# Thin products by rows, a split third norm and an alternating order in a Koopman attention and FFN block

**Trace summary.** The page is one execution under the profiler, slowest core; times in us unless marked ns, Lnnn a source line. Parts: engine busy times, 40 slices in busy tenths (PEclk is TensorE's granted clock), DMA queues, the critical chain, the costliest instruction groups (busy, mean ns, idle before and its releaser), DMA issues.

```text
span 1020.2 us, 35682 instructions
## 1 busy us (share of the span) xinstructions
PE 850.8 (83%) x15626; PEld 591.8 (58%) x15626; DVE 617.3 (61%) x1294; ACT 478.2 (47%) x940; POOL 270.3 (26%) x314
## 2 busy tenths in 40 slices
PE   5979999689988999777779867788598688968996
PEld 2545555455555565566567555566576566756765
DVE  2222297399980999994082673998967501166664
ACT  2844444245445453433333354665344344547675
POOL 7999300101000100001001112554110210234544
PEclk9989999789989999767777778999677878879998
DMA  9433312653455627755344464322543544112210
GB/s 308 154 121 124 103 63 82 155 155 130 106 141 157 161 71 179 202 148 118 88 89 104 123 159 112 94 68 78 116 99 77 149 90 109 58 56 74 74 53 26
DMA packets 214297, 116.60 MB, mean 114 GB/s; under 512 B 149184, under 2 KB 200768, under 8 KB 213120
## 3 DMA queue, kind: packets, MB, share of 16 engines
q1 hardware_dynamic: 208672, 93.10, 35.5%
q0 software_dynamic: 5472, 21.24, 6.5%
HBM read 61.22 MB, written 53.08 MB: 112 GB/s over the span
## 4 chain that ended last, share of the span: by engine, by line
PE 52%; issue 14%; DVE 7%; DMA 7%; ACT 4%; POOL 3%; SPq 3%; POOLq 0%; DVEq 0%; ACTq 0%
PE psum L1146 11%; PE psum L1299 7%; PE psum L1259 4%; PE psum L1272 4%; PE psum L1168 3%; PE psum L1371 3%; PE psum L1224 3%; PE psum L1284 3%; DMA schur_mem<-lead_d 2%; PE psum L1361 2%; PE psum L1337 2%; PE psum L1198 2%; PE psum L1246 2%; PE psum L1211 2%; POOL hsplit L718 2%
## 5 line engine op out<-in xcount | busy, mean ns | idle before, releaser
L1146 PE MATMUL psum<-wkv,xhat 128*128 128x512 f32 x512 | 243.4, 626 | 10.1 <-ACT xhat L788 10.1
L1018 DVE SCALAR_TENSOR_TENSOR outer<-sweep_mem,rd 128x992 f32<-128x992 f32 (+30 forms) x248 | 191.6, 773 | 8.7
L1024 DVE TENSOR_TENSOR sweep_mem<-sweep_mem,outer 128x992 f32<-128x992 f32 (+30 forms) x248 | 180.8, 729 | 8.6
L1146 PEld LDWEIGHTS psum<-wkv,xhat 128*128 128x128 f32 x512 | 98.0, 199 | 124.0 <-issue 114.5
L796 ACT COPY kv<-psum 128x512 f32<-128x512 f32 x128 | 74.9, 585 | 131.4 <-PE psum L1146 131.3
L718 POOL TENSOR_TENSOR hsplit<-ht,hsplit 128x512 f16<-128x512 f32 x64 | 76.8, 1201 | 195.7 <-ACT hsplit L908 195.6
L903 ACT ACTIVATE ht<-psum,b1c,alpha 128x128 f32<-128x128 f32 x256 | 96.4, 460 | 41.8 <-PE psum L1361 41.7
L1371 PE MATMUL psum<-s2t,hsplit 128*128 128x256 f16 x512 | 66.9, 288 | 2.8 <-POOL hsplit L718 2.8
L1168 PE MATMUL psum<-kv 128*64 128x128 f32 x1024 | 64.7, 280 | 0.0
L1361 PEld LDWEIGHTS psum<-y3t,s1t 128*128 128x128 f16 x1024 | 57.4, 98 | 12.5 <-issue 11.5
L1361 PE MATMUL psum<-y3t,s1t 128*128 128x128 f16 x1024 | 62.7, 220 | 0.7 <-issue 0.7
(11 more groups left out here) (126 smaller groups left out, 1344.8 us busy)
## 6 DMA issues: line engine op xcount, KB each, us to landing
gc_d<-gc SPq DMA_DIRECT2D x32, 512.0 KB, 3.3
schur_mem<-gc_d SPq DMA_DIRECT2D x32, 384.0 KB, 5.1
f_d<-fac SPq DMA_DIRECT2D x16, 512.0 KB, 3.4
fl<-f_d SPq DMA_DIRECT2D x32, 256.0 KB, 2.7
sv_d<-sv SPq DMA_DIRECT2D x16, 384.0 KB, 3.7
lead_d<-sweep_mem POOLq DMA_DIRECT2D x4, 1024.0 KB, 5.2
schur_mem<-lead_d SPq DMA_DIRECT2D x32, 128.0 KB, 5.0
r_d<-pt SPq DMA_DIRECT2D x16, 256.0 KB, 2.8
```

Of the source, the lines that this page charges most:

```text
L1018: V.scalar_tensor_tensor(out=tile, in0=a[:, t, t + 1:HALF].unsqueeze(2).broadcast_to([P, m, HALF]), scalar=rd[:, t:t + 1], in1=a[:, t, t + ...
L1024: V.tensor_tensor(rest, rest, tile, ALU.subtract).then_inc(swept, 1)
L1146: ins = mm(dst[:], xnt[:, c, t], wkv[:, n, t, BANK * half:BANK * (half + 1)], start=t == 0, stop=t == KT - 1)
```

**Timings so far.**

| | before |
|---|---|
| time, median of 2 | 1015.5 us (1013.4 to 1017.59) |
| profiled execution, its own time | 1022.02 us |
| its span | 1020.2 us |
| mean granted TensorE clock | 0.873 |
| TensorE matmul busy | 850.8 us, 83% |
| VectorE busy | 617.3 us, 61% |
| ScalarE busy | 478.2 us, 47% |
| GpSimd busy | 270.3 us, 26% |
| chain that ended last | PE 52%, issue 14%, DVE 7%, DMA 7%, ACT 4%, POOL 3% |

**Reference program.**

```python
x = x + ska_block(layernorm(x))     # N_HEADS 16, HEAD_DIM 64, CHUNK 128, RANK 8
x = x + ffn(layernorm(x))           # D 256, H 1024

def ska_block(x, ...):
    xn = layernorm(x) * g + b
    q, k, v = xn @ Wq, xn @ Wk, xn @ Wv
    # for every head, chunk after chunk, S starts at 0:
    #   G = K.T @ K + 1e-4 * I ;  W = solve(G, K.T @ V)
    #   U = I[:, :8] ; twice: U = qr(W @ U).Q
    #   S = 0.9 * S + U @ (U.T @ W) ;  o = 0.125 * (Q @ S)
    return x + o @ Wo

def ffn(x):                         # bw = mean|w| * sign(w)
    return gelu(x @ bw1.T + b1) @ bw2.T + b2
```

**Modification.**

- Y is computed with the 8 wanted columns as the stationary operand and 64 columns moving, so that its result lies in rows; ScalarE copies it into a new tile `thin`, TensorE transposes it (the new step YT), and ScalarE spreads it into y2. The part of Z that gave zt goes the same way, with the new step ZT. Wo is loaded with its rows in another order.
- The first norm's residual (a subtract and multiply, and an add) moves from GpSimd to VectorE.
- The third norm is transposed whole in fp32; ScalarE casts the high part from PSUM and VectorE subtracts for the low part.
- plan() alternates small and large steps where both can start, prefers the solve streams to the main one from chunk 22 on, and has new weights and load times, among them the start of VectorE (75 for 50) and the loads (7.5, 7.5, 6 and 5 for 6, 6, 5 and 4).

Left out of the diff below: the sharing of mprod's memory with outer (two waits), the semaphores, the calls of the new steps and the smaller changes of times in plan().

```diff
@@ -37,19 +37,22 @@
-BANKS = dict(T=1, KA=1, KB=1, VA=1, VB=1, G=2, FT=2, FB=1, QT=1, SP=1, SX=1, SV=2, S=1, U=2, W=2, Y=1, Z=2, BQ=1, BO=1,
+BANKS = dict(T=1, KA=1, KB=1, VA=1, VB=1, G=2, FT=2, FB=1, QT=1, SP=1, SX=1, SV=2, S=1, U=2, W=2, Y=2, YT=1, Z=2, ZT=1, BQ=1, BO=1,
              NB=1, AU=1, AT=1, Y3=1, HID=2, OUT=1)
-PE_WEIGHT = dict(T=.3, KA=1.7, KB=1.7, VA=1.7, VB=1.7, G=1.85, FT=.9, FB=.5, QT=.9, SP=1.15, SX=1.35, SV=1.5, S=.7, U=1.05,
-                 W=1.05, Y=1.0, Z=.95, BQ=1.8, BO=1.8, NB=.5, AU=.9, AT=.95, Y3=.4, HID=1.9, OUT=1.8)
+PE_WEIGHT = dict(T=.31, KA=1.72, KB=1.72, VA=1.72, VB=1.72, G=1.9, FT=.93, FB=.45, QT=1.25, SP=1.25, SX=1.3, SV=1.46, S=.75, U=1.1,
+                 W=1.1, Y=.8, YT=.45, Z=1.2, ZT=.45, BQ=1.87, BO=1.87, NB=.57, AU=.95, AT=.95, Y3=.35, HID=1.87, OUT=1.85)
 ACT_WEIGHT = dict(T=.95, KA=.65, KB=.65, VA=.65, VB=.65, G=1.1, FT=1.1, FB=.4, QT=.65, SP=.65, SX=2.4, SV=.95, S=.45, U=2.1,
-                  W=1.1, Y=.7, Z=.95, BQ=.65, BO=.65, NB=.45, Y3=.65, GE0=2.2, GE1=2.2)
-DVE_WEIGHT = dict(AU=.75, AT=1.3, X3=1.3, OUT=.9)
+                  W=1.1, Y=.9, YT=1.0, Z=1.2, ZT=1.0, BQ=.65, BO=.65, NB=.45, Y3=.45, GE0=2.2, GE1=2.2)
+DVE_WEIGHT = dict(AU=.75, AT=1.4, X3=.45, Y3=.5, OUT=.95)
 POOL_WEIGHT = dict(LO0=1.25, LO1=1.25)
+
+SMALL = ("SP", "SX", "SV", "S", "U", "W", "Y", "YT", "Z", "ZT", "NB", "Y3")
 FFN_PIECES = 11
 QUERIES_FROM = 16
-PE_START, DVE_START = 11.0, 50.0
-LOAD = dict(LC=6.0, LS=6.0, LU=5.0, LF=4.0)
+PE_START, DVE_START = 10.0, 75.0
+MIX_FROM = 22
+LOAD = dict(LC=7.5, LS=7.5, LU=6.0, LF=5.0)
...
+                    Y=[("W", 2 * c + 1)] if step == "Y" else [], YT=[("Y", c)], Z=[("YT", c)], BQ=[("YT", c)], ZT=[("Z", c)], BO=[("ZT", c)],
...
         return dict(LC=[("SP", c - 1), ("SV", c - 2)], SP=[("SX", c - 2)], SX=[("SV", c - 1)], LS=[("U", c - 1)], LU=[("W", 2 * c - 1)],
...
@@ -218,7 +224,7 @@
     schur = [every("LC", "SP", "SX", "SV", part=slice(n, None, 2)) for n in range(2)]
     loads = [every("LS"), every("LU")]
     lead = [(step, 2 * e + n) if step == "W" else (step, e) for e in range(NCH // 2) for step, n in (("S", 0), ("U", 0), ("W", 0), ("W", 1))]
-    tail = every("Y", "Z", "BQ", "BO")
+    tail = every("Y", "YT", "Z", "BQ", "ZT", "BO")
     turn = []
     for r in range(-4, turns + 3):
...
@@ -241,26 +247,28 @@
             put(*stream.pop(0))
     streams = loads + schur + [main, tail, lead, turn]
+    mixed = loads + schur + [tail, lead, main, turn]
+
+    def pause():
+        now["pe"] += .25
+        advance_dve()
+        for b in small_done:
+            at["small", b] = small_done[b]
+
+    last = "T"
     while any(streams):
         for stream in streams:
             settle(stream)
-        heads = [stream for stream in streams if stream and stream[0][0] in BANKS]
-        if not heads:
-            now["pe"] += .25
-            advance_dve()
-            for b in small_done:
-                at["small", b] = small_done[b]
+        mix = not main or main[0][1] >= MIX_FROM
+        able = [stream for stream in (mixed if mix else streams) if stream and stream[0][0] in BANKS
+                and can_start(*stream[0]) <= now["pe"] + .25]
+        if not able:
+            pause()
             continue
-        starts = [can_start(*stream[0]) for stream in heads]
-        first = min(starts)
-        if first > now["pe"] + .25:
-            now["pe"] += .25
-            advance_dve()
-            for b in small_done:
-                at["small", b] = small_done[b]
-            continue
-        k = next(i for i, t in enumerate(starts) if t <= now["pe"] + .25)
-        put(*heads[k].pop(0))
+        large = [stream for stream in able if stream[0][0] not in SMALL]
+        stream = large[0] if last in SMALL and large else able[0]
+        last = stream[0][0]
+        put(*stream.pop(0))
     return order, sweep_order, where, before
...
                 if g:
-                    pool.wait_ge(hat_done, FIRST[g])
-                nc.gpsimd.tensor_tensor(rstd[:, 0:size], spread[:, n, 0:size], half_neg[:, 0:size], ALU.pow
-                                        ).then_inc(rstd_ready, 1)
-                if g:
-                    pool.wait_ge(hat1_done, FIRST[g])
-                nc.gpsimd.tensor_scalar(first[:, 0, 0:size], mv[:, n, 0:size, 1], LN_EPS, None, ALU.add
-                                        ).then_inc(first_ready, 1)
-                pool.wait_ge(first_ready, 2 * g + 1)
-                nc.gpsimd.tensor_tensor(first[:, 1, 0:size], first[:, 0, 0:size], half_neg[:, 0:size], ALU.pow
-                                        ).then_inc(first_ready, 1)
-                pool.wait_ge(x_loaded[n], 16 * (g // 2 + 1))
-                pool.wait_ge(first_ready, 2 * g + 2)
-                if g >= 2:
-                    pool.wait_ge(res_stored[n], 16 * (g // 2))
-                for k in range(size):
-                    nc.gpsimd.tensor_scalar(lng[:, n, k], xg[:, n, k], mv[:, n, k, 0:1], first[:, 1, k:k + 1],
-                                            ALU.subtract, ALU.mult).then_inc(hat1_done, 1)
-                pool.wait_ge(hat1_done, FIRST[g] + size)
-                nc.gpsimd.tensor_tensor(lng[:, n, 0:size], lng[:, n, 0:size], xg[:, n, 0:size], ALU.add).then_inc(res_ready, 1)
+                    pool.wait_ge(res_ready, g)
+                for m in range(2):
+                    nc.gpsimd.tensor_tensor(rstd[:, m, 0:size], spread[:, m, 0:size], half_neg[:, 0:size], ALU.pow
+                                            ).then_inc(rstd_ready, 1)
                 pool.wait_ge(res_ready, g + 1)
-                pool.wait_ge(hat_done, FIRST[g] + size)
                 if g + 2 < len(GROUPS):
                     load_x(g + 2)
...
@@ -852,29 +847,49 @@
                     act.wait_ge(*is_filled("Z", c // 2 - 1))
                 nc.scalar.copy(ww[:, c % 2].rearrange("p k n -> p (k n)"), place("W", c)).then_inc(drain("W", c), 1)
+            def basis_rows(e):
+                act.wait_ge(*is_filled("Y", e))
+                if e:
+                    act.wait_ge(*is_filled("ZT", e - 1))
+                else:
+                    act.wait_ge(cleared, 5)
+                thin_rows("Y", e)
+
+            def thin_rows(step, e):
+                src = pieces(place(step, e), BANK)[:, :, 0:4 * HD].rearrange("p b (c n e) -> p c b n e", c=2, n=2)
+                for c in range(2):
+                    dst = thin[:, c].rearrange("p (n b e) -> p b n e", n=2, b=2)
+                    ins = nc.scalar.copy(dst, src[:, c])
+                ins.then_inc(drain(step, e), 1)
+
             def basis(e):
-                act.wait_ge(*is_filled("Y", e))
+                act.wait_ge(*is_filled("YT", e))
                 if e:
                     act.wait_ge(*is_filled("BQ", e - 1))
                 else:
-                    act.wait_ge(cleared, 4)
-                src = place("Y", e)[:, 0:2 * PAIRS * RANK].rearrange("p (k n r) -> p k n r", n=2, r=RANK)
-                dst = y2[:].rearrange("p (k g r) -> p k g r", g=2 * QUADS, r=RANK)
+                    act.wait_ge(cleared, 5)
+                turned_rows("YT", e, y2)
+
+            def turned_rows(step, e, thin_columns):
+                src = place(step, e).rearrange("p (c n q r) -> p c n q r", c=2, n=2, q=QUADS)[:, :, :, :, 0:RANK]
+                dst = thin_columns[:].rearrange("p (c q n u r) -> p c n q u r", c=2, q=QUADS, n=2, u=QUADS)
                 for a in range(2):
-                    ins = nc.scalar.copy(dst[side(a), :, a::6], src[side(a)])
-                ins.then_inc(drain("Y", e), 1)
+                    for n in range(2):
+                        ins = nc.scalar.copy(dst[side(a), :, n, :, 2 * n + a], src[side(a), :, n])
+                ins.then_inc(drain(step, e), 1)
             def products(e):
                 act.wait_ge(*is_filled("Z", e))
                 wait(act, ms_stored, 16 * e)
                 nc.scalar.copy(ms[:].rearrange("p c n -> p (c n)"), place("Z", e)[:, DM:DM + HD])
+                act.wait_ge(*is_filled("YT", e))
+                thin_rows("Z", e)
+
+            def product_columns(e):
+                act.wait_ge(*is_filled("ZT", e))
                 if e:
                     act.wait_ge(*is_filled("BO", e - 1))
-                src = pieces(place("Z", e), BANK)[:, :, 0:PAIRS * RANK].rearrange("p n (k r) -> p k n r", r=RANK)
-                dst = zt[:].rearrange("p (k g r) -> p k g r", g=2 * QUADS, r=RANK)
-                for a in range(2):
-                    ins = nc.scalar.copy(dst[side(a), :, a::7 - 2 * a], src[side(a)])
-                ins.then_inc(drain("Z", e), 1)
+                turned_rows("ZT", e, zt)
             def factors(step, e, n):
                 act.wait_ge(*is_filled(step, e))
...
@@ -891,7 +906,7 @@
                 act.wait_ge(*is_filled("Y3", r))
                 if r:
                     act.wait_ge(*is_filled("HID", r - 1))
-                nc.scalar.copy(y3t[:].rearrange("p a t r -> p (a t r)"), place("Y3", r)).then_inc(drain("Y3", r), 1)
```

(148 more changed lines are left out.)

22 lines of the change are left out of this document (11 added, 11 removed).

**Predicted.** The prediction took TensorE, busy for 83% of the span, to bound the kernel. Its terms summed as 1015.5 - 12 - 10 - 15 - 5 + 5 + 5, about 984 us, with a range of 955 to 1018.

**After the run.** The kernel now needs 6.6% less time.

| | before | after |
|---|---|---|
| time, median | 1014.04 us (10 runs) | 945.67 us (11 runs, 942.09 to 952.85) |
| ratio to before | 1 | 0.934, 95% interval 0.9305 to 0.9374 |
| profiled execution, its own time | 1022.02 us | 952.85 us |
| span | 1020.2 us | 950.9 us |
| mean granted TensorE clock | 0.873 | 0.931 |

The span is 69.3 us shorter: TensorE is busy for 48.1 us less and idle for 21.2 us less (169.4 to 148.2 us). Executions of one kernel differ by 1% and more, so a few us between two profiles show little.

A forecast was written before the change was run, and what follows sets the result against it.

The forecast's parts named there:

- The residual on VectorE falls in idle time and should cost nothing.: First norm: its residual, moved to VectorE, was to fit into idle time there and add nothing to the sum.
- Net 12 us less: Thin products Y and Z, 400 to 900 us: 38 us saved by the rows form, 26 us added by new transposes.
- longer chains: A cost set against the gains: 5 us added to the forecast time for the longer chains.
- 10 us less: Third norm: less VectorE work ahead of the transposes, against TensorE's 24.7 us wait for x3split; 10 us saved.
- 15 us: 400 to 600 us: projections mixed with solve steps raise the clock from 0.74 to 0.82, saving some 15 us busy time.
- 5 us: Loads planned later, bearing on TensorE's waits for lead_d (30.5 us) and sv_d (12.2 us); 5 us saved.
- The fear of a late last sweep: Delayed projections move the last sweeps back 20 to 30 us: 5 us allowed; at worst near 1030 us (over 2% slower: 0.10).

**Why the direction was right and the size wrong.**

The forecast was 984 us with a range of 955 to 1018; the change took the kernel from 1014.0 to 945.7 us, a ratio of 0.934. Of the 68 us, 18 to 20 are the move of the residual from GpSimd to VectorE, and 49 the cheaper thin products, the new norm and the new plan together. The forecast had nothing for the move, 17 us for the products and the norm, 15 us for the plan. The step that failed is the first: the move alone takes the kernel before to 994.4 us, 20 us less, and putting it back alone takes the kernel after to 964.1 us, 18 more. It is the one part that is worth the same at both ends.

The others brought 49 us, where 32 were forecast, and they can't be divided into prices of their own. With the residual on VectorE in all of them, the medians are:

| | old times in plan() | new times |
|---|---|---|
| old products and norm | 994.4 us | 962.4 us |
| new products and norm | 962.8 us | 949.1 us |
| the same, with the alternation and the mixing | 945.6 us | 945.7 us |

Either the cheaper work or the new times bring 32 us alone, and both bring 45. By the ratios to the kernel before it is 28 us, 35 us and 42 us. So the cheaper work is worth 32 us or 13, the times 32 or 14, and the alternation with the mixing 17, nothing clear of noise (3) or, in the kernel before, 20: it depends on what is in already. (The weights of the unchanged steps in plan() are new only in the last column's second and third row.)

**"The residual on VectorE falls in idle time and should cost nothing."** True of VectorE, and the wrong question: what counted was the engine it left. GpSimd was busy for 47.2 us of the 50 from 50 to 100 us, and two things stood behind it there. TensorE waited for the normalized rows, whose power GpSimd takes between two residuals, so that the Gram matrices of the first sequence were complete 8 us later (copied out at 103.2 us before, 94.9 after). And the first sweep could load them only when the last residual was stored, 6 us later still, since the residuals and the sweep share memory. Off GpSimd, the first sweep started at 105 instead of 120 us. Put back into the changed kernel, the residual alone cost 18 us (964.1 us), and the last of the eight sweeps started 13.7 us later, like the first: that delay ran unabsorbed from the first sweep to the last. The forecast took the share of GpSimd, 26% of the span, for room, and it is an average over a start that was full and a rest that was empty. This is the largest single miss, and enough to put the time outside the range: at 964.1 us it would have been inside.

**"Net 12 us less" for the thin products.** The changed kernel bears the terms out. By rows the two products cost 44.8 us with their idle time, where 48 were forecast (14.9 and 14.5 busy, not 21.8 each), and the transposes 22.9 busy and 3.6 idle, where 26 were forecast: 14.8 us less in all; put back by columns they cost 7 us (953.1 us), with the two intervals touching. What was missed is what the stretches around them do. With the residual moved and the old plan's numbers, the new products and norm save 32 us where the sum had 17 (12 and 10, less 5 for longer chains), and TensorE's busy time goes from 849.5 to 799.8 us, of which the thin groups are only 18 us (69.3 to 51.4). Almost all of the rest is in instructions that both have, at a higher clock: 0.875 and 0.935 in the profiled executions, 0.875 to 0.885 and 0.915 to 0.936 in all four of each. In the stretch from 450 to 500 us of these two kernels the passes of Y by columns (64 stationary, 8 moving) took 49 ns each and the clock was 0.69; by rows they took 14 ns and it was 0.93. The products and the norm were not parted there, and plan() had made another order from them. In the changed kernel the norm put back left the clock at 0.928 to 0.939 and the columns put back left it at 0.916 to 0.925, against 0.931 to 0.943. So the products are the likelier cause, and that is argued, not shown; a low clock doesn't follow from them alone, for with the columns put back into the kernel after, 384 passes with 8 columns moving lay in a stretch of 50 us at 0.91, as many as in the stretch at 0.69. The Trainium skill ("TensorE: Matmul & The Clock Gate", section "LDWEIGHTS (loading the stationary operand)") says that a weight load takes time by its columns alone, columns / 1.2 in ns. The trace agrees in direction and not in size: the shortest load takes 128 ns with 64 columns and 82 ns with 8, and for the 64 passes of Y on one pair of chunks the loads are busy for 1.94 and 0.64 us.

**"10 us less" of waits for the third norm.** The wait for it did fall, from 24.7 to 8.8 us, but TensorE's wait for the state, which VectorE also writes, rose from 10.3 to 26.9 us. Together they are 35.0 and 35.7 us: what went from the one wait came back in the other. Putting the old norm back brought the wait for the state down to 12.1 us and cost 7 us all the same (952.6 us), with the two intervals touching; where those come from stays open.

**"15 us" for the clock between 400 and 600 us, by the mixing of large and small steps.** The clock there rose further than the 0.82 assumed, to 0.86 and 0.87. In the kernel before, the mixing and alternation alone do this (0.84 and 0.89) and bring 20 us, 16 by the ratio: for the kernel that it was worked out on, the term was right. In the changed kernel they are hardly needed: without them the clock is 0.81 and 0.83 there, 0.921 over the span, and the time 949.1 us. That the cheaper products and the plan's times had taken most of the same gain before the rule came is the likely reason; no run shows how.

**"5 us" for the later load times.** Added to the kernel with the residual alone, the times brought 32 us (994.4 to 962.4). The old numbers had a sweep's result back in 5 us and read in 6. In the kernel before, the first solve step began 13.5 us after the end of the first sweep, and 13.5 is what the new numbers say; with the old ones TensorE, which can't change its order, stood before the first solve steps (SP) for 17.5 us in all, and with the new ones for 1.4. But the wait is not the larger part: TensorE's idle time fell by 12.7 us and its busy time by 19, with the same instructions and a clock of 0.896 for 0.875. Taken out of the changed kernel the times cost nothing (945.6 us), the rule taken out 3 us, and both together 17 us: each makes up for the other.

**The fear of a late last sweep** was half right. The projections do end later (some are left after 400 us), and TensorE stood 21.7 us, up to 671.9 us, before the first solve of the third sequence (sv_d). But the last sweep started 49 us sooner, so no slowdown came of it.

**What to carry to other kernels.**

Ask of a moved operation what the engine it leaves was holding up, and read that in windows: an engine with 26% of the span may be full in the one stretch that a long chain starts from. A delay at the head of a chain of dependent stages came through whole at the start of its last sweep. Where the order is fixed ahead of time, the numbers in the plan are part of the kernel: loads planned 1 to 4.5 us shorter, with the two numbers on when VectorE and a sweep may start, cost 32 us here in one kernel, and nothing in another. And of several cures for one stretch, taking out one at a time shows almost nothing; add them one at a time as well, and take out two.

**What the runs showed of the hardware.**

A 64x64 stationary operand with 8 columns moving is dear. At full clock 64 passes of it take 2.04 us, against 0.82 us for 64 passes with 8 stationary columns and 64 moving, though those move eight times as many columns. Stretches with many of the former ran at a clock of 0.69 to 0.79 (450 to 600 us, the kernel before with the residual moved), but with the products of the kernel after by columns again at anything from 0.60 to 1.00, so what sets the clock there stays open. By rows each pass lasts 226 ns in the rows, whose ends are modelled, and the group is busy for 14 ns a pass: an estimate of some sixteen in flight at once, against five by columns (214 and 39 ns). The Trainium skill ("TensorE: Matmul & The Clock Gate", section "Part 3: Packing small matmuls — row/col tiling") says that matmuls in different 32x32 tiles of the array run concurrently, which fits: by rows the results lie in four groups of output rows, by columns in two. No run here parts this from the shorter weight loads.
